# Writing out the loop over pairs of graphs in a graph-attention kernel

## The diff under test

One line: the hardware loop over passes 1 to 7 becomes a Python loop, which writes the seven passes one after another into every engine's program. `it` is then a number, so every target computed from it is a number too.

```diff
--- before.py
+++ after.py
@@ -223,7 +223,7 @@
             far = 1 << 20
             for s in range(STEPS):
                 slot(s, [(At("heads", 0), tile_ops, head_ops, 0, far)])
-            for it in loop(eng, 1, B // 2):
+            for it in range(1, B // 2):
                 for s in range(STEPS):
                     slot(s, [(At("heads", it), tile_ops, head_ops, -far, far)])
             for s in range(NB * (B // 2) + TAIL):
```

## The program it belongs to

```python
def gat_layer(x, graph, W, b):
    h = x @ W
    s = jnp.einsum('bnd,bmd->bnm', h, h) * graph
    s = jnp.where(s == 0.0, -1e16, s)
    a = jax.nn.softmax(s, axis=2)
    return jnp.einsum('bnm,bmd->bnd', a, h) + b
# 8 heads (W: 64 x 128 each), concatenated, leaky_relu,
# then gat_layer once more with W_out (1024 x 64), leaky_relu

x = _layernorm(x + _L0_gnn_ref(x, 0, net_params, adj))     # 2 x relu((A z) W)
x = _layernorm(x + _L1_gnn_ref(x, adj, Wh, bh, W_out, b_out))
x = _layernorm(x + _L2_gnn_ref(x, adj, adj, w2, b2))       # powers of A times x, projected
x = _layernorm(x + _L3_gnn_ref(x, adj, w_self, w_nb, b3))
```

## Baseline

| what | value |
| --- | --- |
| median of 3 runs | 1226.07 us (1225.37 to 1230.37) |
| the profiled execution's own time | 1227.49 us |
| its span in the profile | 1225.6 us, 30884 instructions |
| TensorE matmul busy | 1138.8 us (93%), x10900 |
| TensorE weight load busy | 573.1 us (47%), x10936 |
| VectorE busy | 904.5 us (74%), x2269 |
| ScalarE busy | 820.2 us (67%), x1874 |
| GpSimd busy | 592.3 us (48%), x1035 |
| share of the chain that ended last | TensorE 64%, VectorE 13%, ScalarE 12%, issue 8%, GpSimd 3%, DMA 1% |
| mean granted TensorE clock | 0.985 of full speed |
| instruction fetch (q8 and q14) | 100 packets, 1.64 MB, and 21 packets, 0.17 MB |

### One profiled run, no edit

The page is one execution under the profiler, slowest core; times in us unless marked ns, Lnnn a source line. Parts: engine busy times, 40 slices in busy tenths (PEclk is TensorE's granted clock), DMA queues, the critical chain, the costliest instruction groups (busy, mean ns, idle before and its releaser), DMA issues.

```text
span 1225.6 us, 30884 instructions
## 1 busy us (share of the span) xinstructions
PE 1138.8 (93%) x10900; PEld 573.1 (47%) x10936; DVE 904.5 (74%) x2269; ACT 820.2 (67%) x1874; POOL 592.3 (48%) x1035
## 2 busy tenths in 40 slices
PE   6996999999999999899999999989999999889984
PEld 5552444444444444444444444444444444466472
DVE  6166878877878778777877877877787777575767
ACT  4344788787878778778877877877887776532131
POOL 2044545545555554555555454554544455453426
PEclk9998999999999999999999999999999999999997
DMA  6000000000000000100000000000000000000002
GB/s 142 1 1 9 10 2 10 10 2 11 2 10 2 10 10 2 11 2 10 5 7 10 2 11 2 10 11 2 10 1 2 1 2 2 1 1 1 1 1 68
DMA packets 39497, 12.44 MB, mean 10 GB/s; under 512 B 37840, under 2 KB 38864, under 8 KB 39376
## 3 DMA queue, kind: packets, MB, share of 16 engines
q1 hardware_dynamic: 39376, 10.63, 4.4%
HBM read 4.33 MB, written 2.10 MB: 5 GB/s over the span
## 4 chain that ended last, share of the span: by engine, by line
PE 64%; DVE 13%; ACT 12%; issue 8%; POOL 3%; DMA 1%; DVEq 0%; SPq 0%; ACTq 0%; POOLq 0%
PE PS L1003 21%; PE PS L988 11%; PE PS L973 8%; ACT arena L547 7%; PE PS L963 6%; PE PS L1024 6%; PE PS L888 5%; DVE arena L752 5%; PE PS L869 4%; ACT arena L567 3%; DVE arena L723 1%; DVE arena L675 1%; PE PS L856 1%; POOL arena L393 1%; POOL arena L463 1%
## 5 line engine op out<-in xcount | busy, mean ns | idle before, releaser
L445 POOL TENSOR_SCALAR arena<-arena,rinv 128x512 f32<-128x512 f32 x576 | 400.6, 695 | 422.0 <-DVE rinv L734 391.7
L547 ACT ACTIVATE arena<-arena,negm 128x512 f32<-128x512 f32 x576 | 411.0, 718 | 50.9 <-POOL negm L439 46.9
L723 DVE CUSTOM_DVE_ANT_0 arena<-PS,ADJX 128x512 f32<-128x512 f32 x576 | 370.4, 681 | 4.7 <-PE PS L973 2.8
L988 PEld LDWEIGHTS PS<-ident,arena 64*128 64x128 f32 x4608 | 186.8, 138 | 181.7 <-issue 170.5
L1003 PE MATMUL PS<-arena 128*64 128x512 f32 x1152 | 264.4, 601 | 1.6 <-issue 0.8
L988 PE MATMUL PS<-ident,arena 64*128 64x64 f32 x4608 | 233.2, 229 | 23.1 <-issue 15.3
L973 PE MATMUL PS<-arena 64*128 64x512 f16 x1728 | 237.9, 378 | 0.0
L740 DVE COPY arena<-PS 128x512 f32<-128x512 f32 x288 | 197.4, 686 | 25.1 <-PE PS L988 24.4
L555 ACT ACTIVATE arena<-PS 128x512 f32<-128x512 f32 x288 | 170.8, 593 | 47.2 <-PE PS L988 44.3
L963 PE MATMUL PS<-MASK,IM 64*128 64x512 bf16 x1152 | 176.2, 379 | 2.7 <-DVE arena L715 1.5
L745 DVE TENSOR_TENSOR arena<-PS,arena 128x512 f16<-128x512 f32 x64 | 44.3, 692 | 160.8 <-ACT arena L560 160.8
(11 more groups left out here) (121 smaller groups left out, 1095.4 us busy)
## 6 DMA issues: line engine op xcount, KB each, us to landing
X<-in_x_dram SPq DMA_DIRECT2D x8, 256.0 KB, 5.0
out_dram<-X SPq DMA_DIRECT2D x3, 512.0 KB, 3.8
arena<-in_adj_dram SPq DMA_DIRECT2D x1, 1024.0 KB, 6.0
arena<-in_L_gnn_Wh_dram SPq DMA_DIRECT2D x2, 256.0 KB, 3.8
arena<-arena SPq DMA_TRANSPOSE x32, 2.3
out_dram<-X SPq DMA_DIRECT2D x2, 256.0 KB, 2.6
arena<-in_L_gnn_W_out_dram SPq DMA_DIRECT2D x1, 256.0 KB, 3.6
arena<-in_L_gnn_weight_dram SPq DMA_DIRECT2D x2, 80.0 KB, 3.9
```

The costliest lines, as they stand in the source:

```text
L445: last = pool.tensor_scalar(E[:, r, e, :], E[:, r, e, :], rinv[:, r, e:e + 1], P_SCALE, ALU.mult, ALU.mult)
L547: last = act.activation(E[:, r, e, :], E[:, r, e, :], ACT.Exp, bias=negm[:, r, e:e + 1], accum_out=rsum[:, r, e:e + 1])
L723: dve.tensor_tensor_reduce(out=E[:, r, e, :], in0=scores_of(l)[e], in1=ADJX[:, l % NB, :], scale=1.0, scalar=-3.0e38, op0=ALU.mult, op1=AL ...
L988: last = pe.transpose(turned(h)[:, j, e, :], E[rows, r, e, P * j:P * j + P], ident[rows, rows], tile_position=(F * h, 0))
```

## Expected

The prediction took a closed chain of waits in the attention, mostly on TensorE, with TensorE's loop turns on it, to bound the kernel. Its terms: 1226.1 - 15.3 - 0.5 + 0.5 = 1210.8 us, range 1207 to 1216 us.

## Measured

The kernel now needs 1.3% less time.

The kernel after takes 1209.87 us (median of 4 runs, 1209.45 to 1210.77); the kernel before on the same chip took 1225.72 us (1224.12 to 1230.37). The ratio is 0.9866 with a 95% interval of 0.9846 to 0.9886: 15.9 us less. The profiled executions differ by 16.4 us of span, 1209.2 against 1225.6 us.

What follows compares the result with a forecast made beforehand.

Steps and rivals of the forecast that it cites:

- The turns cost 15.3 us: TensorE's idle time ahead of L988 where the loop turns back six times; on the chain, removed by the change: 15.3 us off.
- The turns of the other engines are hidden behind TensorE's: At the loop's end on engines other than TensorE: the change removes their jumps too, with no separate gain counted.
- A unit of the first pass: One pair of heads in the already written-out pass: 12.90 us against 12.95 in the loop, so added waits were priced at nothing.
- The 0.05 us, if real: Attention units, written out against looped: 56 units would give about 2.8 us back, of which 0.5 us was counted.
- 0.5 us for stops in fetching a longer program: Instruction fetch of the written-out program: a few short stops, 0.5 us added to the time.
- The ring of waits: Attention chain, repeating per pair of heads: transposes, value products, ScalarE exponentials, L567, VectorE maximum, L1024, transposes; 12.95 us in the loop.
- The way to the other side: Straight code fetched late: TensorE stops 2.28 us twice in each of seven passes, 31.9 us, giving 1242.7; slower by over 0.5%: 0.04.
- the 1210.8 us: Whole kernel's predicted time: 1226.1 less 15.3 for turns, less 0.5 for faster units, plus 0.5 for fetch stops.

## Review

### Why the time came out as predicted, and which terms were missed

The main cause of the 15.9 us is TensorE's program alone, and it is two things of 27 us together: its six stops where the loop turned back (15.3 us) and semaphore targets that it computed in a register (11.6 us). Waits that the written-out code adds on the other engines take some 10 us back. With TensorE written out and the four other engines left in their loops the kernel took 1198.5 us; with everything written out, 1209.9 us.

| term | shown by | us |
| --- | --- | --- |
| TensorE's six turns | loop kept, its branch announced by a hint: 1226.2 to 1210.9 us | -15.3 |
| TensorE's loop written out, targets still in a register | 1210.9 (hinted loop) to 1210.1 us | -0.8 |
| TensorE's targets as numbers, not in a register | TensorE written out, the others in loops: 1210.1 to 1198.5 us | -11.6 |
| the four others written out, without the added waits | 1198.5 to 1199.6 us | +1.1 |
| waits added on VectorE | straight, with them against without any: 1206.2 against 1199.6 us | +6.6 |
| waits added on ScalarE and GpSimd | straight, all against VectorE's alone: 1209.9 against 1206.2 us | +3.7 |
| sum | | -16.3 |

The rows lead step by step from the kernel before to the kernel after. Their sum is 16.3 us where 15.9 were measured; the median of the kernel before moved between 1225.7 and 1229.6 us over the comparisons that the terms come from, so the first row is known to some 4 us only.

The time over one unit of work (one pair of heads, the period of the chain) shows the same. L1003 are the products with the values, L1024 the product with the output weights; "straight" is written out:

| TensorE | the others | one unit, us | L1003 to L1024 | L1024 to L1003 |
| --- | --- | --- | --- | --- |
| loop | loop (before) | 12.94 | 8.35 | 4.58 |
| straight | loop | 12.71 | 8.34 | 4.37 |
| straight, register targets | loop | 12.94 | 8.34 | 4.60 |
| loop | straight | 13.13 | 8.48 | 4.66 |
| straight | straight (after) | 12.90 | 8.48 | 4.43 |
| straight | straight, without the added waits | 12.71 | 8.33 | 4.38 |

Numbers in TensorE's program take 0.23 us off the unit whatever the others do (0.21 us on the mean, as every fourth unit is 0.09 us longer with them); the added waits put 0.19 us on it whatever TensorE does. The register targets act in the part that TensorE does itself, the waits mostly in the part over ScalarE and VectorE.

Point by point:

- The turns cost 15.3 us, all of it on the chain, and they go: right. With the branch announced by a hint instruction and nothing else changed the kernel gained 15.3 us (the 95% interval of the ratio, 0.984 to 0.989, is 13 to 20 us). Only TensorE stops for 2.3 to 2.8 us; VectorE has at most 0.3 us of idle time at a turn, ScalarE and GpSimd none that no engine ended. That the stop is a fetch rests on the traces: a packet of TensorE's fetch queue lies within each of the six closing branches, 3.29 to 3.85 us long, and none within the six of 0.34 to 0.36 us with the hint; TensorE has no idle time ahead of the four matmuls of its shortest loop; and when the body was made two passes long VectorE, ScalarE and GpSimd stopped at each turn as well, VectorE for 3.0 us at most.
- The turns of the other engines are hidden behind TensorE's: right. With the others in their loops and TensorE straight the kernel was the fastest of all, 1198.5 us, with 12.71 to 12.81 us for every unit, those over a turn included. Writing the others out as well, without the added waits, gave nothing more (1199.6 us).
- A unit of the first pass, written out, takes 12.90 us and the loop's 12.95, so the added waits were priced at nothing: this step failed. The waits cost 10.2 us (1209.9 with them, 1199.6 without). The first pass, from which the price was read, differs from the loop in two things that cost time, not one: it has the added waits, and TensorE's targets in it are numbers. 12.90 against 12.94 us is the balance of +0.19 and -0.23 us. As a model of the whole straight program the first pass was right, so the sum held; as the price of the waits the figure was wrong by all of it.
- The 0.05 us, if real, gives up to 2.8 us over 56 units, of which 0.5 us was counted: the units did not become faster on the mean. With every fourth one 0.09 us longer, they are 12.96 us in the kernel after against 12.94 in the loop.
- 0.5 us for stops in fetching a longer program: none was seen on TensorE, though the fetch queue of the other engines moved 57 packets where it had moved 21.
- The ring of waits, "the exponentials on ScalarE, L567, the maximum on VectorE": right for the loop, where VectorE's step (L752) is the larger-of-two of a leaky relu and not the maximum of the softmax. In the kernel after another ring is the longer one: it leaves ScalarE after one operation and runs over five operations of VectorE, among them that maximum (L723). The first pass of the kernel before ran over that ring already (from 165 to 178 us L723 is 9.2% of its chain), a sign that its unit was made up otherwise than the loop's. Without the added waits the straight program went back to the loop's ring.
- The way to the other side, late fetching of the straight code, did not happen: TensorE's fetch queue moved 86 packets where the loop had 100, and no idle time of TensorE ahead of the transposes is left without a releaser.

So the 1210.8 us came within 0.9 us by one right term and two unseen ones, +10 and -12 us, that nearly cancel. The closeness is in that part luck.

The register targets were never a term at all. Their instructions are 32 ns each in TensorE's queue (the median; x75 between 190 and 290 us in the kernel before), and TensorE is busy for 98.6 of these 100 us, so they looked hidden. The chain had the sign: the second transposes of a pair of steps are 0.71 us in the loop and 0.53 us in the first pass, 0.18 of the 0.23 us.

### What to carry to other kernels

This loop and its unrolled form differ in three things that cost time: turns, targets computed in registers, and whatever waits a builder leaves out when a target isn't a number. Price each for each engine, and before taking a written-out part of the kernel as the model for the rest, list everything in which it differs from the loop; equal times can be two prices that cancel. Here unrolling the one engine whose body is long, or unrolling all without the extra waits, is worth 26 to 31 us and the plain change 16, and an announced branch gets the 15 us of the turns for one instruction a pass.

A wait that the program does without is not free on an engine that is on the chain, or a step from it: here such waits cost 10.2 us.

Don't take a short record of a branch for the proof that a turn is free. Look at the engine's idle time behind it: ScalarE's closing branch took 45 ns at most in a loop with a body of two passes, and the engine then stood still for 2.5 us.

### What the runs showed of the hardware

- A wait that needs an instruction of its own has a record of 21 to 50 ns in VectorE's queue and of 17 ns in ScalarE's; the added waits together put 0.19 us on a unit of 12.71 us.
- Where a target was computed in a register, TensorE's queue had 32 ns instructions for it, 76 in 100 us, and TensorE, busy for 98.5 of these 100 us, still took 0.21 us longer for each unit of 12.73 us on the mean.
- Whether the loop of an engine stops at its turns goes with the length of its body: VectorE, ScalarE and GpSimd did not stop with 32 steps in the body (0.3 us at most, on VectorE) and stood still for 2.5 to 3.0 us with 64. The packets of their fetch queue went from 21 to 70.
- The hint took 31 to 50 ns and brought the closing branch of TensorE's loop from 3848 ns at most to 357. Without it one packet of TensorE's fetch queue starts within each of the six branches; with it none does, and the first register instruction of the next pass starts 0.48 to 0.51 us after the branch in place of 3.35 to 3.91.
- TensorE's clock can fall after a stop of 2.3 to 3.0 us: it stood at 0.57 to 0.67 in the 4 us behind all six stops with the others straight, behind both with the body of two passes, and behind one of six in the kernel before, where that cost 1.65 us. Whether this makes the wider spread of the kernels with stops (1224.1 to 1232.4 us, 1214.7 to 1220.3 us, against 1198.1 to 1200.3 us with TensorE straight) was not traced run by run. Stops are not all of it: with the branch announced there are none, and the runs still spread from 1208.8 to 1212.6 us.
